# Token attention of a fused multimodal kernel: a transposed second score product in place of turned probabilities

## The edit

The row maxima are still taken from a score product with the queries as output rows (now against keys that are zeroed outside the attention's strip of 32 rows, made by POOL). The negated maxima of four query tiles are then added to the queries as two more rows, by an identity product and four small products into one PSUM bank, which ACT copies out. A second score product has keys as output rows and these shifted queries as columns; exp of it, without bias, gives the transposed probabilities directly, so that the turned blocks and their copies go. The value product has 65 columns: one attention's values and a column of ones, which gives the sums. A unit of the second product is an attention and a tile of 128 keys. The maxima run four units ahead of the exp, across the border of turns. The next batch element's projections are spread over steps 4 to 13 of the turn before, and the second half of its values at step 0; before the loop the first batch element's projections, four score products and one shift are done. Outputs are normalised once for four tiles, in place of once for each unit. At the turn's end DVE takes the text's residual and statistics ahead of those of the token output.

```diff
...
+        k_strips = sb1("k_strips", [P, 4, TOK], F32R)
+        q_shift = sb1("q_shift", [P, 2, TOK], F32R)
+        v_tok = sb1("v_tok", [P, TT, 4, CH + 1])
         probT = sb1("probT", [P, 2, TOK])
         nmax = sb1("nmax", [P, UNITS])
-        psum_e = sb1("psum_e", [P, UNITS])
-        rsum = sb1("rsum", [P, UNITS])
-        intra = sb1("intra", [P, 2, CH])
+        nmax_cols = sb1("nmax_cols", [P, TT, P], F32R)
+        rsum = sb1("rsum", [P, 4, TT])
+        intra = sb1("intra", [P, TT, CH])
+        inter = sb1("inter", [P, TT, CH])
...
-        BANK_XT, BANK_Q, BANK_K, BANK_V = 0, 1, 0, 2
-        BANK_S, BANK_T, BANK_O = 0, 2, 3
+        BANK_S, BANK_ST, BANK_PRE, BANK_O = 0, 1, 2, 3
+        ROW_MAX = 3 * DQ
+        AT_VB, AT_X, AT_K, AT_Q, AT_QT, AT_VA = 0, 4, 6, 8, 12, 13
+        S_FIRST = {0: 0, 1: 2, 2: 3, 4: 4, 5: 6, 6: 7, 8: 8, 9: 10, 10: 11, 13: 13, 14: 15}
+        S_SECOND = {0: 1, 4: 5, 8: 9, 12: 12, 13: 14}
...
+            def key_strip(b, a, first=False):
+
+                pool.wait_ge(S["k_ready"], nth(b, 1, 1))
+                if not first:
+                    pool.wait_ge(S["turned_full"], nth(b, UNITS, 4 * a + 4 - UNITS))
+                pool.tensor_tensor(k_strips[:, a, :], kT[:, :].bitcast(F32), strip[:, a:a + 1].broadcast_to([P, TOK]), ALU.mult).then_inc(S["k_strip"], 1)
+
+            for a in range(4):
+                key_strip(0, a, first=True)
...
-            with pool.Fori(0, LAYERS) as l:
+            def first_loop_turn(l, last=False):
                 add_bias(pool, bo_r, l)
+                if not last:
+                    key_strip(l + 1, 0)
+                    key_strip(l + 1, 1)
                 rstd_txt(l, 2)
                 add_bias(pool, b2_r, l)
+                if not last:
+                    key_strip(l + 1, 2)
 
                 pool.wait_ge(S["e_high"], nth(l, 1, 1))
                 experts = bass.ds(2 * l, 2)
                 pool.tensor_tensor(w1_l[:, experts, :], w1_raw[:, :, :], w1_h[:, experts, :].bitcast(F32), ALU.subtract).then_inc(S["e_split"], 1)
+                if not last:
+                    key_strip(l + 1, 3)
+                rstd_txt(l, 3)
...
-            def tok_scores(b, n):
-                i, a = divmod(n, 4)
-                if n == 0:
-                    pe.wait_ge(S["q_ready"], nth(b, 1, 1))
-                    pe.wait_ge(S["k_ready"], nth(b, 1, 1))
-                if n >= 2:
-                    pe.wait_ge(S["prob_ready"], nth(b, UNITS, n - 1))
-                rows_ = slice(32 * a, 32 * a + 3 * DQ)
-                pe.matmul(ps[:, BANK_S + n % 2, :], qT[rows_, i * P:(i + 1) * P], kT[rows_, :], start=True, stop=True).then_inc(S["score_full"], 1)
-
-            def tok_turn(b, n):
+            def tok_scores(b, u, first=False):
+                a, i = divmod(u, 4)
+                if i == 0:
+                    pe.wait_ge(S["k_strip"], nth(b, 4, a + 1))
+                    if a == 0:
+                        pe.wait_ge(S["q_ready"], nth(b, 1, 1))
+                    if not first:
+                        pe.wait_ge(S["q_shifted"], nth(b, 4, a))
+                else:
+                    pe.wait_ge(S["max_ready"], nth(b, UNITS, u))
+                pe.matmul(ps[:, BANK_S, :], qT[:, i * P:(i + 1) * P], k_strips[:, a, :], start=True, stop=True).then_inc(S["score_full"], 1)
+
+            def tok_shift_queries(b, a):
+
+                pe.wait_ge(S["nmax_split"], nth(b, 4, a + 1))
+                pe.matmul(ps[:, BANK_S, :], ident_r[:, :], qT[:, :], start=True, stop=False, skip_group_check=True)
+                for i in range(TT):
+                    mm = pe.matmul(ps[:, BANK_S, i * P:(i + 1) * P], nmax_cols[:, i, :], ident_r[:, :],
+                                   start=False, stop=True, skip_group_check=True)
+                mm.then_inc(S["shift_full"], 1)
+
+            def tok_turned_scores(b, n):
+                a, j = divmod(n, 4)
+                if j == 0:
+                    pe.wait_ge(S["q_shifted"], nth(b, 4, a + 1))
+                if n >= 1:
+                    pe.wait_ge(S["prob_ready"], nth(b, UNITS, n))
+                pe.matmul(ps[:, BANK_ST, :], k_strips[:, a, j * P:(j + 1) * P], q_shift[:, a % 2, :], start=True, stop=True).then_inc(S["turned_full"], 1)
+
+            def tok_values(b, n):
+
+                a, j = divmod(n, 4)
                 pe.wait_ge(S["prob_ready"], nth(b, UNITS, n + 1))
+                if j == 0:
+                    pe.wait_ge(S["out_done"], nth(b, 4, a + 1))
                 if n == 0:
                     pe.wait_ge(S["va_ready"], nth(b, 1, 1))
+                if n == 8:
                     pe.wait_ge(S["vb_ready"], nth(b, 1, 1))
-                else:
-                    pe.wait_ge(S["probT_ready"], nth(b, UNITS, n))
-                for j in range(TT):
-                    mm = transpose(ps[:, BANK_T, j * P:(j + 1) * P], prob[:, n % 2, j * P:(j + 1) * P], P)
-                mm.then_inc(S["probT_full"], 1)
-
-            def tok_values(b, n):
-
-                a = n % 4
-                pe.wait_ge(S["probT_ready"], nth(b, UNITS, n + 1))
-                pe.wait_ge(S["out_done"], nth(b, UNITS, n + 1))
-                for j in range(TT):
-                    mm = pe.matmul(ps[:, BANK_O, 0:2 * CH], probT[:, n % 2, j * P:(j + 1) * P],
-                                   v_tok[:, j, a // 2 * 2 * CH:(a // 2 + 1) * 2 * CH], start=(j == 0), stop=(j == TT - 1))
-                mm.then_inc(S["out_full"], 1)
+                for i in range(TT):
+                    mm = pe.matmul(ps[:, BANK_O, i * (CH + 1):(i + 1) * (CH + 1)], probT[:, n % 2, i * P:(i + 1) * P],
+                                   v_tok[:, j, a, :], start=(j == 0 and i == 0), stop=(j == TT - 1), skip_group_check=True)
+                mm.then_inc(S["value_done"], 1)
...
-                tok_project_v(t)
+                def scores(u):
+                    if u is not None and u < 12:
+                        tok_scores(t, u + 4)
+                    elif u is not None and not last:
+                        tok_scores(t + 1, u - 12)
+
                 for n in range(UNITS + 2):
                     if n < UNITS:
-                        tok_scores(t, n)
+                        tok_turned_scores(t, n)
+                    if n % 4 == 3 and (n < UNITS - 1 or not last):
+                        if n < UNITS - 1:
+                            tok_shift_queries(t, n // 4 + 1)
+                        else:
+                            tok_shift_queries(t + 1, 0)
+                    scores(S_FIRST.get(n))
+                    if n == AT_VB:
+                        tok_project_v(t, 1)
                     if n == AT_TURN1:
                         txt_turn_norm(t, 1)
                     if n == AT_PROJECT:
                         txt_turn_ctx(t)
                     if n == AT_OUT:
                         txt_out(t)
-                    if n == UNITS and not last:
-                        tok_turn_x(t + 1)
                     if n == AT_TURN2:
                         txt_turn_norm(t, 2)
                     if 1 <= n <= UNITS:
-                        tok_turn(t, n - 1)
-                    if n == UNITS + 1 and not last:
-                        tok_project_qk(t + 1)
-                    if n >= 2:
-                        tok_values(t, n - 2)
+                        tok_values(t, n - 1)
+                    if not last:
+                        if n == AT_X:
+                            tok_turn_x(t + 1)
+                        if n == AT_K:
+                            tok_project_k(t + 1)
+                        if n == AT_Q:
+                            tok_project_q(t + 1)
+                        if n == AT_VA:
+                            tok_project_v(t + 1, 0)
                     if n in AT_TURN:
                         txt_turn_probs(t, AT_TURN.index(n), 1)
                     if n == AT_UP:
                         txt_up(t)
                     if n == AT_DOWN:
                         txt_down(t)
+                    scores(S_SECOND.get(n))
 
             pe.wait_ge(S["const_pool"], 2)
-            tok_turn_x(0)
+            tok_turn_x(0, first=True)
             pe.wait_ge(S["qk_repeated"], 1)
-            tok_project_qk(0)
+            tok_project_k(0)
+            tok_project_q(0)
+            tok_project_v(0, 0)
+            for i in range(TT):
+                tok_scores(0, i, first=True)
+            tok_shift_queries(0, 0)
...
-            def tok_max(b, n):
-                dve.wait_ge(S["score_full"], nth(b, UNITS, n + 1))
-                dve.tensor_reduce(nmax[:, n:n + 1], ps[:, n % 2, :], AX.X, ALU.max, negate=True).then_inc(S["max_ready"], 1)
-
-            def tok_rsum(b, n):
-                dve.wait_ge(S["prob_ready"], nth(b, UNITS, n + 1))
-                dve.reciprocal(rsum[:, n:n + 1], psum_e[:, n:n + 1])
-
-            def tok_out(b, n):
-                i, a = divmod(n, 4)
...
+            def tok_max(b, u):
+                a, i = divmod(u, 4)
```

(143 more changed lines are left out.)

48 lines of the change are left out of this document (25 added, 23 removed).

## The computation

```python
def _attn(q, k, v, scale):
    scores = jnp.einsum('bld,bmd->blm', q, k) / scale
    w = jax.nn.softmax(scores, axis=-1)
    return jnp.einsum('blm,bmd->bld', w, v)
ecg = x[:, :, :, 0]
pcg = x[:, :, :, 1]
qkv_ecg_intra = _attn(proj(ecg, w1), proj(ecg, w2), proj(ecg, w3), scale)
qkv_ecg_inter = _attn(proj(ecg, w4), proj(pcg, w5), proj(pcg, w6), scale)
ecg_out = qkv_ecg_inter + alpha * qkv_ecg_intra
...
return jnp.concatenate([ecg_out, pcg_out], axis=-1)
```

## Where the time went without the edit

| what | value |
|---|---|
| median of 3 runs | 805.11 us (804.04 to 807.6) |
| the profiled execution | 808.75 us, span 807.0 us |
| PE busy | 721.0 us (89% of the span), 4371 instructions |
| DVE, ACT, POOL busy | 504.5, 410.3, 109.3 us |
| score products of the token attention | first at 22.5 us, last at 274.7 us |
| PE turned blocks / value products of the token attention | 44.9 / 75.9 us busy in the records |
| ACT exp / copy of the turned blocks | 44.0 / 38.1 us busy |
| DVE row maxima | 44.0 us busy |

### One profiled run, no edit

One profiled execution on the slowest core, in us unless ns is written; L12 is line 12 of the kernel. 1 busy time (PEld: TensorE's weight loads), 2 busy tenths in 40 slices (PEclk: granted clock), 3 DMA queues, 4 the chain that ended last, 5 costly groups with the idle time before them and its releaser, 6 DMA issues.

```text
span 807.0 us, 13553 instructions
## 1 busy us (share of the span) xinstructions
PE 721.0 (89%) x4371; PEld 546.2 (68%) x4371; DVE 504.5 (63%) x1154; ACT 410.3 (51%) x847; POOL 109.3 (14%) x151
## 2 busy tenths in 40 slices
PE   3898998999989877988898599759999999999997
PEld 1687777777868744773676266426678888888896
DVE  3656666576475555554555546455657787787787
ACT  2456354554455553136014134513458777887775
POOL 4102202101110220102112700170010000000000
PEclk9899798889879988999699669858999999999999
DMA  3200100200060000000000000000004111111010
GB/s 90 58 2 18 62 0 3 65 10 3 21 183 2 1 0 1 2 1 0 0 0 9 0 0 1 1 0 0 0 31 131 53 53 52 52 52 54 24 38 9
DMA packets 25586, 21.83 MB, mean 27 GB/s; under 512 B 3766, under 2 KB 19516, under 8 KB 25551
## 3 DMA queue, kind: packets, MB, share of 16 engines
q1 hardware_dynamic: 25423, 21.23, 9.0%
q0 software_dynamic: 128, 0.16, 0.1%
HBM read 19.94 MB, written 1.28 MB: 26 GB/s over the span
## 4 chain that ended last, share of the span: by engine, by line
PE 59%; issue 25%; DVE 5%; POOL 4%; ACT 3%; POOLq 2%; DVEq 1%; SPq 1%; ACTq 0%; DMA 0%
PE ps L1027 13%; PE ps L1036 12%; PE ps L930 5%; PE ps L597 5%; PE ps L959 4%; PE ps L835 3%; PE ps L852 2%; PE ps L646 2%; POOL ssr L580 2%; PE ps L830 2%; PE ps L818 2%; PE ps L871 1%; PE ps L866 1%; PE ps L608 1%; PE ps L722 1%
## 5 line engine op out<-in xcount | busy, mean ns | idle before, releaser
L1722 ACT ACTIVATE hid<-ps,vcol_f 128x512 f32<-128x512 f32 (+1 forms) x160 | 107.2, 675 | 43.0 <-PE ps L1027 42.9
L1474 DVE TENSOR_TENSOR hid_l<-hid,hid_h 128x512 fp32r<-128x512 f32 (+1 forms) x160 | 103.3, 648 | 35.7 <-ACT hid_h L1724 31.9
L1724 ACT ACTIVATE hid_h<-ps,vcol_f 128x512 fp32r<-128x512 f32 (+1 forms) x120 | 80.6, 672 | 0.0
L646 PE MATMUL ps<-v_tok,probT 128*128 128x128 f32 x512 | 75.9, 297 | 5.0 <-DVE intra L1099 4.4
L1526 ACT ACTIVATE prob<-ps,nmax 128x512 f32<-128x512 f32 x64 | 44.0, 687 | 63.4 <-DVE nmax L1087 61.1
L646 PEld LDWEIGHTS ps<-v_tok,probT 128*128 128x128 f32 x512 | 70.2, 212 | 8.3 <-issue 8.1
L1027 PE MATMUL ps<-y_h,w_h 128*128 (+2 forms) x160 | 61.3, 383 | 0.4 <-ACT hid_h L1724 0.4
L1027 PE MATMUL ps<-y_l,w_h 128*128 (+2 forms) x160 | 60.8, 380 | 0.0
L1027 PE MATMUL ps<-y_h,w_l 128*128 (+2 forms) x160 | 60.6, 379 | 0.0
L1036 PE MATMUL ps<-hid_h,w_l 128*128 128x512 f32 (+1 forms) x160 | 59.6, 373 | 0.0
L1036 PE MATMUL ps<-hid_l,w_h 128*128 128x512 f32 (+1 forms) x160 | 59.5, 372 | 0.0
(11 more groups left out here) (262 smaller groups left out, 1448.7 us busy)
## 6 DMA issues: line engine op xcount, KB each, us to landing
gate_b<-gimg_d SPq DMA_DIRECT2D x32, 256.0 KB, 3.2
w<-in_L_txt_W SPq DMA_DIRECT2D x8, 256.0 KB, 2.8
w_raw<-in_L_ffn_W SPq DMA_DIRECT2D x8, 256.0 KB, 3.5
w_e<-in_L_ffn_W SPq DMA_DIRECT2D x8, 256.0 KB, 4.7
gate_b<-gtxt_d SPq DMA_DIRECT2D x8, 154.0 KB, 2.9
x_in<-in_x SPq DMA_DIRECT2D x4, 256.0 KB, 3.9
out<-seq SPq DMA_DIRECT2D x4, 256.0 KB
w_k<-in_L_txt_Wk SPq DMA_DIRECT2D x4, 64.0 KB, 1.8
```

The source lines that it names most:

```text
L646: mm = pe.matmul(ps[:, BANK_O, 0:2 * CH], probT[:, n % 2, j * P:(j + 1) * P], v_tok[:, j, a // 2 * 2 * CH:(a // 2 + 1) * 2 * CH], start=(j ...
L1474: dve.tensor_tensor(hid_l[:, e % 2, f, 0:width], hid[:, n % 4, 0:width], hid_h[:, e % 2, f, 0:width].bitcast(F32), ALU.subtract).then_inc( ...
L1722: op = act.activation(hid[:, n % 4, 0:width], ps[:, n % 4, 0:width], ACT.Gelu_apprx_tanh, bias=bias)
L1724: op = act.activation(hid_h[:, e % 2, f, 0:width], ps[:, n % 4, 0:width], ACT.Gelu_apprx_tanh, bias=bias)
```

## Expected

It took PE as nearly the bound in the first loop. Terms of 10 - 16 - 9 us, with half of the 16 us gain lost in steps with text, gave about -7 us: 798 us, range 784 to 813.

## Measured

The edit cost 10.4% of the run time.

The changed kernel takes 891.41 us (median of 4 runs, 888.36 to 906.22) against 806.36 us, a ratio of 1.104 (95% interval 1.098 to 1.109): 85 us slower, where 798 us was forecast. Run again beside the experiments it took 896.91 us against 809.06 us.

What follows compares the result with a forecast made beforehand.

Steps and rivals of the forecast that it cites:

- The value product stays bound by its loads, so it keeps about 0.9 us a unit.: First loop: narrowing from 128 to 65 columns leaves the product bound by eight weight loads, about 0.9 us.
- the sum: Forecast total: 10 - 16 - 9 us, with half of the waiting gain lost in steps with text: about -7 us.
- PE's work grows by 0.15 us a unit, since a second score product costs 0.43 us.: First loop: second score product and shift outweigh the removed turned blocks; 10 us more PE work over 64 units.
- Waits fall from 0.4 to 0.1 or 0.2 us a unit, as the maxima run four units ahead.: First loop: a shorter chain inside each unit wins 15 to 18 us of PE waiting over 64 units.
- At the border of the turns 9 us are won.: Three borders: exp wait and projections' chain hidden behind the text's last product, about 3 us each.
- The strongest way to the other side: Full-price second product and shifts, plus new waits, cancel the early maxima's gain: about 815 us; chance of slower 0.20.

## Looking back

### Why the prediction was wrong

**Main cause, shown.** The largest single cause of the 85 us is TensorE's granted clock, which the narrow value product keeps low: the width alone is worth 47 us. The first loop runs at a mean granted clock of 0.75 where it ran at 0.90. With the 65 columns padded with zeros to 128, and nothing else changed, the changed kernel took 850 us in place of 897, its loop 282 in place of 330 us, at clock 0.89; and the kernel before, with its value product cut from 128 to 64 columns, took 846 us in place of 809, at clock 0.77. The second cause is that row maxima became waits of PE: taking the same maxima at better places was worth 24 us with the padded product. The other 17 us of the repeated pair (897 and 809 us) were not taken apart.

A ladder of measured kernels gives the sizes: 809 us before; 781 us with the new structure wide, without maxima and first products and with one normalisation moved; 826 us with maxima, first products and their prologue, wide and with three moves (two maxima ahead of the text's statistics, that normalisation one step later, the text's setup ahead of the first maxima) (+45); 850 us, still wide, in the order and with the prologue of the change (+24); 897 us with 65 columns (+47).

Point by point:

- *"The value product stays bound by its loads, so it keeps about 0.9 us a unit."* Right at equal clock, and this was the trap. At 2.4 GHz eight matmuls of 65 columns take 1.05 us, as those of 128 did (1.06 us before). The forecast treated such a product as free to narrow. But at equal load time the narrow one left TensorE at 1.2 GHz for stretches of up to 17 us (up to 7 us with 128 columns in the same kernel), and the products in them took 1.6 to 1.9 times as long. **The step that failed is the one that was not in the sum: that work keeps its clock when its mix changes.** The sum put this term at nothing, and it measured 47 us. Length times clock went from about 230 to 248 us in the loop; by this rough estimate the other 57 of its 75 us are clock, and padding gave 48 of them back.
- *"PE's work grows by 0.15 us a unit, since a second score product costs 0.43 us."* Too high. At full clock the next product starts 0.31 or 0.23 us after one of the new 128-row products of 512 columns. The 0.43 us were read behind the old product of 24 rows, where the next load starts only after 0.25 us of idle of the loader, marked in the row itself; behind the new products it starts sooner. Whether the core of the idea saves work is not shown: without first products and maxima, padded and with one normalisation moved, the kernel took 781 us, 28 us less than before, but the kernel before was not run without its maxima.
- *"Waits fall from 0.4 to 0.1 or 0.2 us a unit, as the maxima run four units ahead."* Wrong in sign, and the second step that failed: the sum had 16 us won here and kept half of it. PE waited 36 us for maxima alone. All first products share one PSUM bank, so each waits for the maximum of the one before, and two follow each other over the border of a step. DVE takes the maximum in its program's order: where that is behind a text normalisation (2.79 us) or the statistics at the turn's end, PE stands 4.1 and 3.4 us. Running ahead did not help here: PE stands at the next first product in its program until its bank is free, though nothing needs that product yet. Taking the same maxima at better places (three moves) brought 24 us with the wide product.
- *"At the border of the turns 9 us are won."* Not seen. PE's wait of 2.35 us for exp behind a table load is gone, but the projections that moved away had covered another one. PE now waits for the activation of the text's hidden layer, behind ACT's other table load, 5.6 us in four waits; the kernel before shows no such wait (rows below). At the same border it waits 3.4 us for a maximum behind the statistics, and the first projections, four products and four maxima now stand one after another ahead of the loop: the first transposed product starts at 31.7 us where the first score product started at 22.5.

```profile
106.62 1.28 ACT L1648 ACT_TABLE_LOAD   x1 [2.13 <-PE ps L772]
...
109.71 3.72 PE L779 MATMUL ps<-w,gact 128*77 128x128 f32 x32 [1.66 <-ACT gact L1648]
```

- *The strongest way to the other side*, 815 us by new waits (one PSUM bank for maxima, DVE's long text operations, key strips on POOL), had the right direction and two of the right waits; for the key strips no wait of PE of any size shows. With the clock brought back by padding the kernel took 850 us, so the waits were sized too small, and the fall of the clock was not in this rival either.

Waits and clock are not independent. Without maxima and wide, moving one normalisation cut the waits for the attention's output by 13 us and the time by 31, with the clock up from 0.90 to 0.96. But waits alone are not the cause: the three moves at 65 columns cut PE's waits for maxima from 36 to 25 us and left the loop at 0.73, and the narrowed kernel before was at 0.52 in a stretch of 29 us in which PE's records leave no gap. The Trainium skill (TensorE: Matmul & The Clock Gate, What's actually happening) ties the lower clock to an idle engine and the full one to a busy one. The long waits here agree with that; the 29 us in which PE's records leave no gap do not, and here the measurement decides. A load of 128 columns took 121 ns at 2.4 GHz (0.97 us for eight), with a value product of either width, and one of 77 columns 74 ns (1.18 us for sixteen). The Trainium skill (TensorE: Matmul & The Clock Gate, LDWEIGHTS (loading the stationary operand)) lets a load's time go by its columns, which gives an estimate of 107 ns for 128 columns. The trace agrees on the columns, with 13% more time for 128; but at 1.2 GHz the eight loads took 1.83 us, so the clock counts as well.

What stays open: what it is in a narrow product that keeps the clock down, since only its width was varied; whether the padded columns' values matter (they were zeros in the padded kernel and real values in the kernel before, with an effect of the same direction); what the new structure saves against a kernel before without maxima; and why the best ordered kernel (826 us) did not get faster but took 833 us with the normalisation spread over three steps and four banks for the first four products. No version of the new structure with maxima came under the kernel before.

### What to carry to other kernels

Before you narrow a TensorE product that is bound by its loads, count on the time at either clock: a product that costs nothing to keep wide may be what keeps the other work at 2.4 GHz. Read the granted clock by stage in every comparison, and compare length times clock: it is a quick and rough first split of clock from work and waits (248 and 251 us here for the loops of two kernels 47 us apart). And an operation moved "ahead" still waits for its buffer where the program reaches it: look up what the releasing engine does just before. Such waits can cost more than they last: here one move that took 13 us of them away gave 31 us, and three moves that took 11 us of waits for maxima away gave 24 us. In the kernel before, spreading a normalisation gave only 3 us.

### What the runs showed of the hardware that I had not expected

- Less work made a kernel slower: 64, 96 and 128 columns in a value product whose loads stay the same gave 846, 823 and 809 us, at a granted clock in the loop of 0.77, 0.83 and 0.90.
- TensorE without a gap in its records for 29 us had a mean granted clock of 0.52, nearly all of it at the lower of its two levels.
- With the operands swapped, 512 columns streaming against a loaded block of only 65 columns, the loop's clock was 0.91, near the 0.95 of the padded product in the same order and far from the 0.73 of the narrow one.
- The narrow product did not make the clock fall much more often, it kept it down longer: 16 stretches of up to 17 us at the lower clock with 65 columns, 12 of up to 7 us with 128.
